# Summing the states of a Mamba block with accumulating fp32 transposes, and gating with tokens on partitions

## The diff under test

The identity and the state tile change places in the state sum: the state tile, 128 channels by 128 tokens at a time, is the stationary operand and the identity the moving one, marked as a transpose and accumulating. The sum then stands with tokens on partitions. A matmul of zeros opens the two banks. The gate's own projection (Z) is made with tokens on partitions, in two pieces of 512 columns where there were four of 256. The gated product is transposed back by TensorE (8 transposes, at states 3 and 4 of the next unit) and copied out of PSUM by ScalarE (states 7 and 8); the output projection stands at states 6 and 7 of TensorE's program, one token tile each. The evacuation by VectorE stays at state 8.

```diff
-        sz = [area((24 + 4 * i) * KB, NDI, MC) for i in range(2)]
+        sz = [area((24 + 4 * i) * KB, MT, DI) for i in range(2)]
...
-            X, Z, XD, LG, OUT, XN, XE = "x", "z", "xd", "lg", "out", "xn", "xe"
+            X, Z, XD, LG, YZ, OUT, XN, XE = "x", "z", "xd", "lg", "yz", "out", "xn", "xe"
             AHEAD = {X: 2, XD: 1, LG: 1, Z: 1}
             PRE_PE = {0: (XD, 0), 1: (LG, 0), 2: (LG, 1), 8: (X, 0), 9: (X, 1), 10: (X, 2),
-                      11: (X, 3), 12: (Z, 0), 13: (Z, 1), 14: (Z, 2), 15: (Z, 3)}
-            Z_ACT, XD_ACT, LG_ACT = {0: 0, 1: 1, 2: 2, 3: 3}, 4, {5: 0, 6: 1}
-            OUT_PE, OUT_DVE = {3: (0, 0), 4: (0, 1), 5: (1, 0), 6: (1, 1)}, 8
+                      11: (X, 3), 12: (Z, 0), 13: (Z, 1)}
+            Z_ACT, XD_ACT, LG_ACT = {0: 0, 1: 1}, 4, {5: 0, 6: 1}
+            YZ_PE, YZ_ACT = {3: 0, 4: 1}, {7: 0, 8: 1}
+            OUT_PE, OUT_DVE = {6: 0, 7: 1}, 8
             XN_PE = {8: (0, 0), 9: (0, 1), 10: (1, 0), 11: (1, 1)}
...
                 def pre_slot(piece):
 
-                    at = 5 if AT[piece] < NFIRST and AT[piece] % 2 == 0 else 6
-                    return bank(at)[:, 0:{X: XW, LG: 2 * MC, OUT: MT * C}.get(piece[0], MC)]
+                    at = 5 if AT.get(piece, NFIRST) < NFIRST and AT[piece] % 2 == 0 else 6
+                    if piece[0] == YZ and piece[1] == NU - 1:
+                        at = 6 + piece[2]
+                    return bank(at)[:, 0:{X: XW, LG: 2 * MC, OUT: MT * C, Z: DI, YZ: NDI * P}.get(piece[0], MC)]
+
+                def gated_y(g):
+
+                    return u_[g % 3] if g < NU - 1 else hb[DS - 1]
...
-                    sp.wait_ge(gated, NU - 1)
+                    sp.wait_ge(out_mm, NU - 1)
...
-                        d, z, y = UNITS[g][0], sz[g % 2], bank(0, 2).rearrange("p (e t) -> p e t", t=MC)
+                        z, y = sz[g % 2], bank(0, 2).rearrange("p (i d) -> p i d", d=DI)
...
-                        if kind in (X, Z):
-                            row = (i if kind == X else NDI + i) * P
-                            x0 = c * MC + (PAD if kind == Z or d else 0)
+                        if kind == X:
+                            x0 = c * MC + (PAD if d else 0)
                             for k in range(KC):
-                                mm = nc.tensor.matmul(o, inT[:, d, k, row:row + P],
-                                                      xnp[:, k, x0:x0 + (XW if kind == X else MC)],
+                                mm = nc.tensor.matmul(o, inT[:, d, k, i * P:(i + 1) * P], xnp[:, k, x0:x0 + XW],
                                                       start=(k == 0), stop=(k == KC - 1))
+                        elif kind == Z:
+                            t0 = c * MC + i * P
+                            for k in range(KC):
+                                mm = nc.tensor.matmul(o, xnT[:, k, t0:t0 + P], inT[:, d, k, DI:], start=(k == 0),
+                                                      stop=(k == KC - 1))
...
-                    def project(g, t, half):
+                    def turned(g, i):
+
+                        if i == 0:
+                            pe.wait_ge(gated, g + 1)
+                        if g < NU - 1:
+                            take_slot((YZ, g, i))
+                        o = pre_slot((YZ, g, i))
+                        for e in range(NDI):
+                            mm = nc.tensor.transpose(o[:, e * P:(e + 1) * P], sz[g % 2][:, i, e * P:(e + 1) * P],
+                                                     ident[:])
+                        mm.then_inc(yz_mm, 1)
+
+                    def project(g, t):
 
                         d, c = UNITS[g]
-                        if (t, half) == (0, 0):
-                            pe.wait_ge(gated, g + 1)
-                            if g < NU - 1:
-                                take_slot((OUT, g, 0))
+                        pe.wait_ge(yz_ev, MT * g + t + 1)
+                        if t == 0 and g < NU - 1:
+                            take_slot((OUT, g, 0))
                         o = out_slot(g)[:, t * C:(t + 1) * C]
-                        for e in (2 * half, 2 * half + 1):
-                            mm = nc.tensor.matmul(o, sz[g % 2][:, e, t * P:(t + 1) * P], WcT[:, d, e, :],
+                        for e in range(NDI):
+                            mm = nc.tensor.matmul(o, gated_y(g)[:, e, t * P:(t + 1) * P], WcT[:, d, e, :],
                                                   start=(e == 0), stop=(d == 1 and e == NDI - 1))
                         if d == 0:
                             t0 = c * MC + t * P
-                            mm = nc.tensor.matmul(o, xnT[:, half, t0:t0 + P], PxT[:, half, :], start=False,
-                                                  stop=(half == 1))
-                        if (t, half) == (MT - 1, 1):
+                            for k in range(KC):
+                                mm = nc.tensor.matmul(o, xnT[:, k, t0:t0 + P], PxT[:, k, :], start=False,
+                                                      stop=(k == KC - 1))
+                        if t == MT - 1:
                             mm.then_inc(out_mm, 1)
...
-                    def add_state(h, first, last):
-                        for j in range(2):
-                            mm = nc.tensor.matmul(bank(j), ident[:], h[:, 2 * j:2 * j + 2, :]
-                                                  .rearrange("p e t -> p (e t)"), start=first, stop=last)
+                    zeros = ident[0:PARTS, PARTS:PARTS + 1].bitcast(BF16)[:, 0:1]
+
+                    def open_sum():
+
+                        for i in range(MT):
+                            nc.tensor.matmul(bank(i), ones[:], zeros.broadcast_to([PARTS, DI]),
+                                             start=True, stop=False)
+
+                    def add_state(h, last):
+                        for i in range(MT):
+                            for e in range(NDI):
+                                mm = nc.tensor.matmul(bank(i)[:, e * P:(e + 1) * P], h[:, e, i * P:(i + 1) * P],
+                                                      ident[:], start=False, stop=(last and e == NDI - 1),
+                                                      is_transpose=True)
                         return mm
 
                     def state_sum(m):
@@ -1409,21 +1447,24 @@
                         g, n, w = m // DS, m % DS, NTH[m]
                         opens = w in (0, weighed(g - 1))
                         pe.wait_ge(cm, w + 1)
-                        if opens and g:
-                            pe.wait_ge(gated, g)
-                        add_state(hc[w % RC], opens, n == DS - 1).then_inc(sig, 1)
+                        if opens:
+                            if g:
+                                pe.wait_ge(gated, g)
+                            open_sum()
+                        add_state(hc[w % RC], n == DS - 1).then_inc(sig, 1)
 
                     def pooled_sum(g, i):
 
                         pe.wait_ge(pw, pooled(g - 1) + i + 1)
-                        add_state(hb[POOL_STATES[i]], False, False).then_inc(psig, 1)
+                        add_state(hb[POOL_STATES[i]], False).then_inc(psig, 1)
 
                     def through(g):
 
                         d = UNITS[g][0]
-                        for e in range(NDI):
-                            nc.tensor.matmul(bank(0, 2)[:, e * MC:(e + 1) * MC], Ddiag[:, d, e, :], u_[g % 3][:, e, :],
-                                             start=False, stop=False)
+                        for i in range(MT):
+                            for e in range(NDI):
+                                nc.tensor.matmul(bank(i)[:, e * P:(e + 1) * P], u_[g % 3][:, e, i * P:(i + 1) * P],
+                                                 Ddiag[:, d, e, :], start=False, stop=False)
...
                             if g and n in OUT_PE:
-                                project(g - 1, *OUT_PE[n])
+                                project(g - 1, OUT_PE[n])
...
-                    for part in OUT_PE.values():
-                        project(NU - 1, *part)
+                    for i in range(MT):
+                        turned(NU - 1, i)
+                    for i in range(MT):
+                        project(NU - 1, i)
...
+                    def gated_out(g, i):
+
+                        act.wait_ge(yz_mm, MT * g + i + 1)
+                        nc.scalar.copy(gated_y(g)[:, :, i * P:(i + 1) * P],
+                                       pre_slot((YZ, g, i)).rearrange("p (e t) -> p e t", t=P)).then_inc(yz_ev, 1)
+
                     def ahead(g, n):
+                        if g and n in YZ_ACT:
+                            gated_out(g - 1, YZ_ACT[n])
...
+                        if s == UP_FIRST - 1:
+                            for i in range(MT):
+                                gated_out(NU - 1, i)
```

More of the change, by code:

```diff
@@ L827, in pe_piece @@
             def pe_piece(g, n):
+                if g and n in YZ_PE:
+                    return YZ, g - 1, YZ_PE[n]
```

(18 more changed lines are left out.)

## What the kernel has to compute

```python
delta = softplus(dt @ dt_w.T + dt_b)
dA = exp(einsum('bld,dn->bldn', delta, A))
dBu = einsum('bld,bln,bld->bldn', delta, Bm, u)
def step(h, inputs):
    a, b, c = inputs
    h = a * h + b
    return (h, einsum('bdn,bn->bd', h, c))       # the sum over the 16 states
...
y = moveaxis(ys, 0, 1) + u * Dp
return y * silu(z) @ out_w.T                     # the gate product, then the projection
```

## The kernel as it stood

| what | value |
|---|---|
| time, median of 3 runs | 7169.19 us (7169.05 to 7170.25) |
| span of the profiled execution | 7165.8 us |
| TensorE matmul busy | 5750.5 us, 80% |
| VectorE busy | 5422.6 us, 76% |
| GpSimd busy | 4487.6 us, 63% |
| ScalarE busy | 3527.9 us, 49% |
| state sum, L1403 (4096 matmul records) | 2059.8 us busy |
| scan, L1204 (1024) | 2317.2 us busy |
| product with C, L1214 (856) | 1022.0 us busy |

### Profiler output for the unedited kernel

How to read it: one execution, slowest core, us unless ns; L and a number is a source line. 1 busy time by engine, 2 the same in 40 slices (tenths; PEclk the granted TensorE clock), 3 DMA queues, 4 the chain that set the end, 5 groups by cost and what they waited for, 6 DMA issues and landing times. The chain is left out here.

```text
span 7165.8 us, 59936 instructions
## 1 busy us (share of the span) xinstructions
PE 5750.5 (80%) x18532; PEld 3309.9 (46%) x18532; DVE 5422.6 (76%) x6112; ACT 3527.9 (49%) x6962; POOL 4487.6 (63%) x2668
## 2 busy tenths in 40 slices
PE   5778788887888877878778887798877988778887
PEld 4444364443544435544355443554435544454444
DVE  5579954899648995489854998549986499765996
ACT  1177611775127751277512774137741377413773
POOL 3179841897419974199641996419954299543994
PEclk8899998999999998999989999899998999989999
DMA  2011110111101111011110111101111011110111
GB/s 87 17 36 43 39 47 17 40 44 39 43 22 38 43 49 37 15 41 43 46 37 15 41 43 46 43 9 43 43 46 43 12 42 44 41 43 13 46 43 41
DMA packets 238126, 271.70 MB, mean 38 GB/s; under 512 B 144906, under 2 KB 194994, under 8 KB 231860
## 3 DMA queue, kind: packets, MB, share of 16 engines
q1 hardware_dynamic: 237748, 267.25, 11.6%
HBM read 246.13 MB, written 21.07 MB: 37 GB/s over the span
## 5 line engine op out<-in xcount | busy, mean ns | idle before, releaser
L1204 DVE TENSOR_TENSOR_SCAN wk<-ps,wk 128x1024 f32<-128x1024 f32 x1024 | 2317.2, 2276 | 161.3 <-ACT ps L1716 128.8
L1866 POOL TENSOR_TENSOR wk<-wk 128x1024 f32<-128x1024 f32 x1024 | 2381.6, 2359 | 8.1
L1403 PE MATMUL ps<-wk,ident 128*128 128x512 f32 x4096 | 2059.8, 631 | 24.2 <-DVE wk L1224 24.2
L1716 ACT ACTIVATE ps<-wk,Aneg 128x255 f32<-128x255 f32 x4096 | 1702.1, 461 | 596.1 <-DVE wk L1204 583.9
L440 POOL TENSOR_SCALAR rstd<-mv 128x4 f32<-128x4 f32 x146 | 38.1, 261 | 1974.1 <-DVE mv L433 1974.1
L1403 PEld LDWEIGHTS ps<-wk,ident 128*128 128x128 f32 x4096 | 752.4, 201 | 668.2 <-issue 628.0
L1214 DVE TENSOR_TENSOR wk<-wk,ps 128x1024 f32<-128x1024 f32 x856 | 1022.0, 1194 | 11.2 <-DVE wk L1204 5.7
L1398 PE MATMUL ps<-wk,sel 112*128 112x256 bf16 x856 | 245.5, 287 | 622.3 <-DVE wk L1214 608.8
L546 POOL TENSOR_TENSOR wk<-wk 128x4096 f32<-128x4096 f32 x64 | 529.6, 8281 | 295.0 <-ACT wk L668 295.0
L1346 PE MATMUL ps<-xnp,inT 128*128 128x256 f32 (+1 forms) x2048 | 572.1, 406 | 88.5 <-ACT wk L1568 62.8
L1346 PEld LDWEIGHTS ps<-xnp,inT 128*128 128x128 f32 x2048 | 407.8, 203 | 347.1 <-issue 126.0
(11 more groups left out here) (198 smaller groups left out, 8006.5 us busy)
## 6 DMA issues: line engine op xcount, KB each, us to landing
wk<-bc_scr SPq DMA_DIRECT2D x256, 512.0 KB, 3.6
wk<-bc_scr SPq DMA_DIRECT2D x56, 384.0 KB, 3.5
wk<-in_wgT SPq DMA_DIRECT2D x8, 1536.0 KB, 6.6
wk<-in_wuT SPq DMA_DIRECT2D x8, 1536.0 KB, 9.6
wk<-in_wdn SPq DMA_DIRECT2D x8, 1536.0 KB, 6.5
wk<-in_x SPq DMA_DIRECT2D x18, 512.0 KB, 4.0
o_scr<-wk SPq DMA_DIRECT2D x64, 128.0 KB, 3.0
wk<-o_scr SPq DMA_DIRECT2D x32, 256.0 KB, 3.6
```

The source lines that it names most:

```text
L1204: V.tensor_tensor_scan(h, in_time(d, flat(decay(m))), h, 0.0, ALU.mult, ALU.add).then_inc(scanned, 1)
L1403: mm = nc.tensor.matmul(bank(j), ident[:], h[:, 2 * j:2 * j + 2, :] .rearrange("p e t -> p (e t)"), start=first, stop=last)
L1716: nc.scalar.activation(decay(m)[:, e, rest(d)], dl[g % 2][:, e, rest(d)], ACT.Exp, scale=Aneg[:, d, e, n:n + 1]).then_inc(dA_done, 1)
L1866: nc.gpsimd.tensor_tensor(hb[n], du[g % 2], col(Bb[j % 2][:, n % NB, :]) .broadcast_to([P, NDI, MC]), ALU.mult).then_inc(dbu, 1)
```

## Expected

VectorE was taken to set the pace. Net +19 us per sequence and about 1 for the tail, times 8, gave +160 us, 7329, taken as 7320 us; range 7245 to 7400, slower 0.86.

## On the chip

Slower: a run takes 2.8% more time than it did.

The kernel takes 7367.49 us (median of 4 runs, 7363.9 to 7369.87) where the kernel before takes 7169.12: 1.0277 times as long, 95% interval 1.0262 to 1.0291, +198 us.

The account below looks back on a forecast made before the run.

Parts of the forecast that it names:

- VectorE sets the pace, and TensorE's saved time is off the path: State-space stage: VectorE busy 56.95 of 59.00 us a unit; TensorE saves some 14 us, nearly all off the path.
- The evacuation waits 3.4 us in backward and 4.5 in forward units: Output evacuation on VectorE: projection behind state 7's sum makes it wait 3.4 or 4.5 us instead of 0.65.
- In forward units the first tile runs about 1 us late: Output projection in forward units: its first token tile also runs about 1 us late.
- ScalarE's two copies are hidden by this wait, with its old 1.1 us: ScalarE: two 0.6 us copies, less about 0.4 from merged gate pieces, hidden by evacuation's wait together with scan's 1.1 us.
- +1.7 us in 3 backward units and +3.5 us in 4 forward ones: Net per sequence: +1.7 us in each of 3 units and +3.5 in each of 4, 19 us.
- The tail of each sequence, about +1 us: Sequence end: transposes and copy before the last projection, less the shorter last sum, add about 1 us.

## Review

### Why the prediction was right in its direction and main term, and where its sizes were off

The main cause of the 198 us by which the kernel became slower is the place of the output projection in TensorE's program, behind the sum of state 7, while VectorE's evacuation of it stayed at state 8. VectorE's wait ahead of that evacuation grew from 84.8 to 300.4 us. Moving the projection to states 6 and 7 in the kernel before, and nothing else, made that one 272 us slower; moving it to states 4 and 5 in the changed kernel without the transposes back and their copies made it 208 us faster, 7195.3 us.

- **VectorE sets the pace, and TensorE's saved time is off the path.** Right for the kernel before. One state's sum takes 1.04 us at the full clock instead of 1.88, TensorE is 283 us less busy, and the kernel is slower. In the changed kernel the saving is not off the path: with the old sum put back there the time was 7575.5 us, 208 more. The evacuation's wait has only 31.6 us of that; the scans waited 78.0 us more for ScalarE, in one unit behind a first sum that took 3.78 us at the lower clock.
- **The evacuation waits 3.4 us in backward and 4.5 in forward units.** Right within half a microsecond where TensorE has its full clock: 2.98 us in 16 of 24 backward units, 4.11 to 4.12 in 13 of 32 forward ones. This step failed in the rest: 19 forward units show 4.98 to 6.05 us, and the last backward unit of each sequence 4.36 to 4.73. First tile and evacuation of a forward unit, then the sum of state 6, first tile and evacuation of the last backward unit:

```profile
1405.92 2.92 PE L1396 MATMUL ps<-WcT,wk 128*128 128x256 f32 x8
...
1413.33 0.69 DVE L1239 TENSOR_TENSOR ytok<-ps,pb 128x512 f32<-128x512 f32 x1 [6.05 <-PE ps L1401]
```

```profile
1799.39 1.91 PE L1440 MATMUL ps<-ident,wk 128*128 128x128 f32 x8
1801.10 3.30 PE L1396 MATMUL ps<-WcT,wk 128*128 128x256 f32 x8
...
1807.16 0.69 DVE L1239 TENSOR_TENSOR ytok<-ps,ytok 128x512 f32<-128x512 f32 x1 [4.70 <-PE ps L1396]
```

In the forward unit the sums of states 5 and 6 took 1.91 and 1.92 us instead of 1.04, and the first tile 2.92 instead of 1.89; in the backward one the tile took 3.30, and the stretch from 1798 to 1803 us had a granted clock of 0.50. The prediction had no term for the lower clock.
- **In forward units the first tile runs about 1 us late.** At the full clock it was 0.33 us: in the third forward unit of the second sequence the product of state 7 ended at 1534.14 us and TensorE came to that state at 1534.47. The parts given for a forward unit, 4.5 less 0.65 and 1.1, make 2.75 us, and 3.75 with this 1 us, so the 3.5 of the sum does not follow from them.
- **ScalarE's two copies are hidden by this wait, with its old 1.1 us.** This step failed in two of the three backward units. It had 1.2 us of copies less 0.4. Of the copies 1.15 us stand in ScalarE's chain, and with them 0.49 us of waiting for the transposes back and the slower matmuls that feed it. In the first two backward units of the second sequence the scan of state 10 therefore still waits 0.95 and 0.80 us for ScalarE, of 1.12 and 1.86 before; in the first of them it starts 2.16 us later in its unit. That is small in this kernel, an estimated 14 us (1.75 a sequence, times 8). With the evacuation moved one state later in the changed kernel, its wait fell by 201 us and the scans' wait for ScalarE rose by 145.5: the hidden chain is nearly as long as the open one, and only 89 us came back.
- **+1.7 us in 3 backward units and +3.5 us in 4 forward ones.** From one gate product of VectorE to the next, in us, in the second sequence:

| | forward, 4 units | backward, 3 units | sum |
|---|---|---|---|
| before | 59.00, 59.03, 60.35, 58.99 | 58.99, 72.16, 53.91 | 422.43 |
| after | 63.70, 63.16, 63.05, 63.18 | 61.28, 74.21, 57.93 | 446.51 |

That is +3.9 us on average in forward and +2.8 in backward units, 24.1 us a sequence where the prediction had 19; times 8, 193 us. The three backward units grew by 2.29, 2.05 and 4.02 us: nearly half of the excess of 5 is the last one, with its evacuation at the lower clock. Part of the forward excess is a wait the prediction didn't have: the first conv operation of the unit waited 0.43 to 1.21 us for ScalarE, whose input comes from TensorE behind the late projection.
- **The tail of each sequence, about +1 us.** Right: the last evacuation waits 7.62 us instead of 5.67, and the gate product ahead of it 1.19 instead of 2.16.

The result of 7367 us lies above the predicted 7320 and inside the range, with the predicted mechanism as its main part. The prediction counted each chain at TensorE's full clock, and took a chain that ends just behind another for a free one.

The kernel with the transposed sum, no turning back and an early projection took 7195.3 us, still 25 us above the kernel before. That kernel leaves out the transposes back and the copies, which the change needs, so 7195 is not the time of the whole computation. Its scans wait 42 us more for ScalarE. How much of that comes from the clock was not separated. The transposed sum and the lower clock that came with it, 0.852 on average, together cost no more than 25 us there.

### What to carry to other kernels

When work moves by one step in an engine's program, look for what the new place stands behind: here a matmul group of 2 us slid behind a sum that depends on the very engine which then waits for the group, and 0.65 us of waiting became 3 to 6. Before a wait is called a cover for added work, add up the covered engine's own chain to the same instruction; when two chains end close to one another, shortening one gives back only a part, here 89 of 201 us. An engine that is made faster off the path buys slack only if the program lets it run ahead. Here each step waits for VectorE: even with the projection early and the transposes back left out, the kernel with the faster sum took 7195.3 us against 7170.3.

### What the runs showed of the hardware

Less work on TensorE went with a lower clock here. Its mean granted clock fell from 0.919 to 0.843 as its busy share fell from 80% to 74%. Windows of the kernel after, in time order (PE, PEld, DVE, ACT, POOL busy, granted clock, DMA share, GB/s):

```profile
1643.40:1650.40 7.00, 6.07 (x18) 3.96 (x18) 7.00 (x5) 4.07 (x11) 6.92 (x4) 0.51 0.17 45
1650.50:1654.20 3.70, 3.02 (x16) 2.62 (x15) 3.70 (x3) 3.21 (x8) 3.70 (x3) 0.56 0.08 28
1654.50:1660.00 5.50, 3.94 (x27) 3.15 (x25) 5.50 (x4) 5.44 (x10) 5.34 (x5) 1.00 0.17 69
1660.50:1664.20 3.70, 3.69 (x25) 3.19 (x25) 0.85 (x2) 3.64 (x6) 3.70 (x3) 1.00 0.04 13
1667.40:1669.60 2.20, 2.19 (x10) 2.19 (x11) 1.30 (x1) 2.20 (x6) 2.12 (x2) 0.50 0.24 89
```

Ahead of the first stretch TensorE had waited 2.53 us for VectorE, done one matmul of 0.28 us and waited 0.94 us more; ahead of the last one it had waited 3.22 us. Both begin at or near the lower level of 1.2 GHz, and eight transposes then take 1.91 to 1.97 us instead of 1.04. So leaving out work can cost: in the changed kernel without the transposes back and their copies a stretch at a granted clock of 0.56 lay on the sum and the projection ahead of an evacuation, the evacuations' wait was 51 us longer in all, and the kernel took 36 us more (7403.5 against 7367.5). That the gaps left by the missing transposes moved that stretch was not tested by itself.

The Trainium skill, TensorE: Matmul & The Clock Gate, Part 4 (PE-mode transpose), measured 128x128 transposes in bf16 and gives about 275 ns for one inside a kernel. The trace of the kernel before has fp32 transposes, eight of them with a mean of 272 ns each and overlapped 1.0 us in all, so in size it agrees. The same section says that the full clock does not engage for transposes. Here the measurement decides against that as a general rule: in the stretches 1654.50 to 1660.00 and 1660.50 to 1664.20 above, transposes mixed with matmuls ran at a granted clock of 1.00. All five kernels with the transposed sum have mean clocks of 0.824 to 0.852, and the three with the sum by matmuls 0.889 to 0.919; but the former also keep TensorE less busy (74 to 76% against 79 to 81%), and no run here tells these two causes apart.
